# Layer 2's query chain placed among layer 1's last head steps, the end of the slot network among the first scores, later latents in three steps, and the ternary sum read ahead of the additions

## The chip, the cores and the metric

The kernel runs on one core of one Trainium2 chip. A core has TensorE (PE, with its weight loads as PEld), VectorE (DVE), ScalarE (ACT), GpSimd (POOL) and SyncE (SP), which starts the DMAs. The metric is the device time of one execution in microseconds (us); a kernel's time is the median of its runs. TensorE's granted clock has two levels here, shown as 1.00 (2.4 GHz) and 0.50 (1.2 GHz).

## The reference

Four layers, each an attention onto a context of 1444 keys and then a feed-forward network, on 8 batches of 100 tokens of 128 features. Every block is added to `x` through the tanh of a gate. What the change touches is the end of layer 1 (its slot network) and layer 2:

```python
x = x + tanh(g_xattn[1]) * L1_xattn(layernorm(x), ctx, ...)
x = x + tanh(g_ffn[1])   * L1_ffn(layernorm(x), ...)            # slots
x = x + tanh(g_xattn[2]) * L2_xattn(ctx, layernorm(x), mask, ...)
x = x + tanh(g_ffn[2])   * L2_ffn(layernorm(x), ...)            # ternary weights

# L1_ffn: 64 slots; each token's 8 best, softmax, one GRU step of the slots, read back
h = gelu(concat(x, slot_mean) @ w1.T + b1)
logits = (h @ w2.T + b2) / (abs(tau) + 0.1)
alpha = softmax over top 8 of logits, 0 elsewhere
gi = (alpha^T x) / (sum_t alpha + 1e-8)
r, z = sigmoid(gi Wr + S Ur), sigmoid(gi Wz + S Uz)
n = tanh(gi Wn + r * (S Un))
out = (alpha @ (((1 - z) * n + z * S) @ wv.T + bv)) @ wo.T + bo

# L2_xattn: 16 heads of 64; keys = context rows and the latents themselves
xn, ln = layernorm(ctx, gx, bx), layernorm(latents, gl, bl)
q = rmsnorm(ln @ Wq) * scale
k, v = split(concat(xn @ Wkv, ln @ Wkv)); k = rmsnorm(k)
out = softmax(q k^T + mask) v @ Wout + bout

# L2_ffn: weights W become sign(W) * min(round(|W| / mean|W|), 1)
```

## The kernel before

Tokens of a batch lie on 100 partitions. The order of work on every engine is written out by hand: each engine has its own program, and semaphores join them. There is no planner; an instruction runs when those ahead of it in its engine's program are issued and its semaphores are up.

**Layer 1's attention** is an order of units, `attention_order()`, for 16 steps `j` (8 to 15 are layer 1's batches 0 to 7), with 24 exponential units `u` in each. `SLOT_FORWARD` places the slot network of batches 0 to 5 (`EARLY1`) and the preparation of layer 2's first two context stages (`c_centre`, `c_square`, `c_variance`, `c_scale`; `contexts[0]` is `ctxT`, `contexts[1]` is `ctxk`) among the last two steps; its first number is the unit, counted from step 14's start. After the last unit come "sums" and then four "turned" and "taken" pairs, which turn the weighted sums (PE), divide them (DVE), add the two attentions, turn the heads, and project them. Only then is the attention output of batch 7 in `wideB`.

**The stretch between the layers** (from `g = LATE1`, line 1093 on PE, 1584 on ACT, 2447 on DVE) holds two chains. One is the slot network of batches 6 and 7 (`LATE1`): residual and layernorm on DVE, tokens turned, hidden layer, logits, best 8, softmax, slot inputs, gates, candidate, new state, values, outputs, result in `x`. The other is the query chain of layer 2's batch 0: the context turned (`turn_context`, L1014, 13 chunks of 121 rows, the last one the latents `lat`), norms of the keys (`norms`, `late,xkT`, two matmuls of 512 columns), the query (`project_queries`), its squares summed (DVE L2370 and L2371), raised to the power -0.5 on POOL (`invert_norms`, L1801), normalised (`normalise_queries`, L2384), turned (L1030), carried through the key weights into `qeff` (`carry_queries`, 16 matmuls). Layernorms of rows are `rows_mean`, `rows_square`, `rows_variance` (which asks POOL for a power of -0.5, L1768) and `rows_scale` (which waits for it).

**Layer 2** takes 8 batches. Each has a score loop over 13 chunks `c` (the norms of chunk `c+1`, then 4 matmuls `qeff,xkT` into two slots; ACT scales 12 heads of a chunk into `S_all`, L1617, DVE 4, L2521, and DVE keeps the running maximum in `M`, L2536), a turn of the maxima (L1150, L2550), shifts, exponentials, and the weighted sum of the contexts on PE. In that last part DVE adds the exponentials up (`add_probs`, L2439), prepares the context of batch `b+2` together with POOL and ACT, and PE turns and carries the next batch's queries (at `c` 9 and 11). When PE is through (`a2_keys_used`) ACT (L1654) and DVE (L2599, L2600) copy the sums out; the next batch's second score slot needs DVE's copy (`a2_contexts_copied_by_dve`). PSUM use goes by three slots of two banks in the order of `layer2_order()`; `before_fill` makes PE wait until the slot's use before is emptied.

Latents of batches 0 and 1 are made between the layers, those of 2 to 5 at the end of batch 0 and of 6 and 7 at the end of batch 1 (`late_latents`, all on DVE). In batch 6 (`TERNARY`) PE adds up the absolute weights of the ternary layer (slot 1), and `set_ternary` on DVE reads that sum; the next user of slot 1 is the turned query of batch 7.

## Time and profile before

| | |
|---|---|
| median of 3 runs | 2288.28 us (2283.11 to 2296.60) |
| the profiled execution | 2292.27 us |
| its span, first to last instruction | 2290.5 us |
| PE, DVE, ACT, POOL busy | 90%, 69%, 55%, 22% of the span |
| mean granted clock | 0.923 |
| from the last head step to the first norms of the score loop | 997 to 1033 us |
| score loop of batch 0 | 1033 to 1097 us |
| sums of batches 0, 1 and 6 copied out by ACT | 1160, 1289, 1890 us |

In the timeline a row gives start, duration, engine, line, operation, the tiles written and read, and in brackets the idle time ahead and what ended it. Rows of one kind that follow each other are one row with a count, whose duration runs from the first to the last of them.

### The profile page before, as it was taken

How to read it: one execution, taken by the hardware profiler on the slowest of the kernel's cores; microseconds unless marked ns; L12 is line 12 of the kernel's file. 1: busy time of each engine (PE TensorE's matmuls, PEld its weight loads, DVE VectorE, ACT ScalarE, POOL GpSimd, SP SyncE). 2: the span in 40 equal slices, each digit the busy share in tenths (PEclk: the TensorE clock that was granted, in tenths of full speed). 3: DMA queues.
4: the chain of work that ended last, by engine and by line, in shares of the span. 5: the costliest groups of instructions: out<-in, count | busy, mean ns of one | idle time of the engine just before them, and what ended most of it. 6: DMA issues, size and time to landing. Idle time of an engine off the chain costs nothing.

```text
span 2290.5 us, 41959 instructions
## 1 busy us (share of the span) xinstructions
PE 2064.3 (90%) x17008; PEld 1328.2 (58%) x17008; DVE 1573.0 (69%) x2380; ACT 1250.7 (55%) x2539; POOL 507.3 (22%) x195
## 2 busy tenths in 40 slices
PE   3799988999889999869989999999999989968698
PEld 2466666666556666645546555555555554546476
DVE  5666666666676776557778688888888878835621
ACT  1255544455445553428667677778787848422233
POOL 2111110111011110115234243434343515000000
PEclk6699999999989997659899999999999999988799
DMA  6444542334344553200000000000000000025100
GB/s 94 59 78 75 71 56 39 56 57 65 52 57 61 72 69 48 71 1 1 1 14 1 14 1 14 1 14 1 14 1 14 1 1 14 1 59 170 26 1 8
DMA packets 100896, 83.09 MB, mean 36 GB/s; under 512 B 44253, under 2 KB 96350, under 8 KB 100318
## 3 DMA queue, kind: packets, MB, share of 16 engines
q1 hardware_dynamic: 99838, 80.25, 20.8%
q8 instruction: 134, 2.20, 0.4%
q14 instruction: 60, 0.49, 0.1%
q10 hardware_dynamic: 864, 0.15, 0.1%
HBM read 40.63 MB, written 0.41 MB: 18 GB/s over the span
## 4 chain that ended last, share of the span: by engine, by line
PE 56%; DVE 27%; ACT 7%; issue 5%; POOL 2%; DMA 1%; DVEq 0%; ACTq 0%; SPq 0%; POOLq 0%
PE psum L720 54%; DVE M L2536 6%; DVE n L2370 4%; DVE arena L2294 3%; ACT arena L1617 2%; DVE arena L2521 2%; POOL rk L1801 1%; ACT arena L1526 1%; DVE arena L2565 1%; ACT arena L1476 1%; DVE arena L2289 1%; DVE n L2371 1%; PE psum L906 1%; DVE M L2439 1%; ACT arena L1480 1%
## 5 line engine op out<-in xcount | busy, mean ns | idle before, releaser
L1526 ACT ACTIVATE arena<-psum 121x800 f32<-121x800 f32 (+2 forms) x400 | 334.7, 840 | 381.1 <-PE psum L720 379.5
L1801 POOL TENSOR_TENSOR rk<-n,exponents 121x16 f32<-121x16 f32 (+1 forms) x112 | 348.1, 3108 | 440.9 <-DVEq L2372 440.9
L1617 ACT ACTIVATE arena<-psum,rk 121x100 f32<-121x100 f32 (+2 forms) x1248 | 311.3, 363 | 73.6 <-POOL rk L1801 45.9
L2289 DVE CUSTOM_DVE_ANT_0 arena<-psum,arena 100x722 bf16<-100x722 f32 x256 | 225.0, 907 | 141.1 <-PE psum L720 135.5
L720 PE MATMUL psum<-qeff,xkT 128*121 128x400 f32 (+2 forms) x832 | 299.7, 503 | 8.8 <-DVE Psum L2600 7.8
L2294 DVE TENSOR_REDUCE arena<-psum 100x1 f32<-100x722 f32 x256 | 225.3, 906 | 115.1 <-PE psum L720 111.6
L720 PE MATMUL psum<-arena 121*9 121x100 f32 (+3 forms) x6916 | 290.6, 265 | 6.2 <-ACT arena L1739 4.8
L720 PEld LDWEIGHTS psum<-qeff,xkT 128*121 128x121 f32 (+2 forms) x832 | 150.1, 183 | 160.1 <-issue 124.3
L720 PEld LDWEIGHTS psum<-arena 121*9 121x9 f32 (+3 forms) x6916 | 184.5, 99 | 67.5 <-issue 9.5
L720 PE MATMUL psum<-late,xkT 128*121 128x512 f32 (+2 forms) x448 | 218.5, 614 | 2.5 <-DVEq L2526 2.5
L1758 POOL TENSOR_TENSOR qeff<-Psum,arena 128x1444 f32<-128x1444 f32 x16 | 46.9, 2933 | 654.2 <-ACT arena L1476 654.2
L2536 DVE SCALAR_TENSOR_TENSOR M<-arena,kbias,M 121x800 f32<-121x800 f32 (+1 forms) x176 | 178.3, 1049 | 17.6 <-DVE arena L2521 15.8
L2565 DVE TENSOR_TENSOR arena<-arena,mB 121x1600 f32<-121x1600 f32 (+1 forms) x96 | 169.5, 1822 | 3.9 <-DVE xn L2384 1.7
L1642 ACT ACTIVATE arena<-arena,kbias 121x1600 f32<-121x1600 f32 (+1 forms) x88 | 141.6, 1627 | 34.5 <-DVE arena L2565 30.8
L2370 DVE TENSOR_REDUCE n<-Psum 121x16 f32<-121x1024 f32 (+2 forms) x104 | 126.8, 1219 | 27.0 <-ACT Psum L1581 24.3
L720 PEld LDWEIGHTS psum<-late,xkT 128*121 128x121 f32 (+2 forms) x448 | 82.0, 188 | 92.4 <-issue 87.5
L1581 ACT ACTIVATE Psum<-psum 121x1024 f32<-121x1024 f32 (+2 forms) x104 | 111.3, 1070 | 28.1 <-PE psum L720 28.1
L720 PE MATMUL psum<-late,M 96*100 96x361 bf16 (+1 forms) x336 | 96.2, 392 | 30.0 <-issue 14.0
L720 PE MATMUL psum<-arena,M 96*100 96x361 bf16 (+3 forms) x512 | 106.7, 323 | 13.7 <-DVE arena L2294 8.0
L720 PE MATMUL psum<-arena,ctxk 121*128 121x400 f32 (+2 forms) x336 | 112.1, 488 | 2.6 <-ACT arena L1635 1.9
L720 PE MATMUL psum<-arena,identb 121*121 121x400 bf16 (+1 forms) x384 | 102.0, 347 | 10.0 <-DMA M<-arena 4.9
L720 PE MATMUL psum<-arena,ctxT 121*128 121x400 f32 (+1 forms) x288 | 104.5, 515 | 0.0
(534 smaller groups left out, 3078.2 us busy)
## 6 DMA issues: line engine op xcount, KB each, us to landing
ctxT<-in_ctxT SPq DMA_DIRECT2D x17, 722.0 KB, 5.1
late<-arena SPq DMA_DIRECT2D x48, 181.5 KB, 6.2
arena<-arena SPq DMA_DIRECT2D x48, 181.5 KB, 6.5
late<-arena SPq DMA_DIRECT2D x48, 179.5 KB, 7.3
arena<-arena SPq DMA_DIRECT2D x48, 179.5 KB, 6.8
arena<-in_e_W SPq DMA_DIRECT2D x2, 2048.0 KB, 12.9
early<-in_ctxT SPq DMA_DIRECT2D x5, 722.0 KB, 5.6
ctxk<-in_ctx SPq DMA_DIRECT2D x5, 665.5 KB
```

The lines of the kernel that those rows point to most:

```text
L720: return pe.matmul(o, l, r, start=start, stop=stop, skip_group_check=True, **k)
L1526: act.activation(P3[0:r, d % PROBS, :].rearrange("p (a k) -> p a k", a=2), slot(s, r, GROUP), ACT.Exp).then_inc(ring.emptied["act"], 1)
L1581: act.activation(sq[0:rows[c], :].rearrange(pair, a=2), slot(ring.slot_of("norm", b, c), rows[c], BANK), ACT.Square).then_inc(ring.emptied ...
L1617: i = act.activation(S_all[0:r, c, h * T:(h + 1) * T], bank(2 * s + k // 4, r, GROUP)[:, (k % 4) * T:(k % 4 + 1) * T], ACT.Copy, scale=rk[ ...
L1642: act.activation(S_all[0:rows[c], c, :], S_all[0:rows[c], c, :], ACT.Exp, bias=kbias[0:rows[c], b, c:c + 1] if c < NCH else no_bias[0:T, 0 ...
L1758: pool.tensor_tensor(kr, kf, kparts[:, 0, :], ALU.subtract).then_inc(sem("keys_rest"), 1)
L1801: pool.tensor_tensor(rk[0:r, at, :], n2[0:r, at, :], exponents[0:r, 0, :], ALU.pow).then_inc(sem("a2_norms_inverted"), 1)
L2289: i = dve.tensor_tensor_reduce(masked[:, n % 2, :, :], slot(s, T, KQ), mask_rows[:, k0:k0 + 2 * KQ].rearrange("p (a k) -> p a k", a=2), 1. ...
L2294: i = dve.tensor_reduce(top, slot(s, T, KQ), AX.XY, ALU.max)
L2370: link(dve.tensor_reduce(n2[0:r, at, :], squares[0:r, :].rearrange("p (h d) -> p h d", h=H), AX.X, ALU.add))
L2536: i = dve.scalar_tensor_tensor(out=M[0:r, cols], in0=S_all[0:r, c, cols], scalar=bias, in1=M[0:r, cols], op0=ALU.add, op1=ALU.max)
L2565: dve.tensor_tensor(S_all[0:r, c, :], S_all[0:r, c, :], mB[0:r, :], ALU.subtract).then_inc(sem("a2_scores_shifted"), 1)
```

## The change

- In layer 1's last step PE does one step of the query chain after each of the four "turned" units: `turn_context(0, 0)`, `turn_context(0, 1)`, `norms(0, 0)`, `project_queries(0)`. They stood after the attention, between steps of the slots. `context 0 1` comes ahead of the first norm in `layer2_order()`; slots stay the same.
- The latents of batches 0 and 1 are made in three places within the attention: two new entries of `SLOT_FORWARD` at units 44 and 46 (`l_first`, `l_second`), and the last scale, gain and bias right after the copy of the last sums. The scaling of `contexts[1]` (`c_scale` 1, at 44 until now) goes behind the attention.
- Between the layers stay the slots up to `weigh_slots`, and the queries' normalising, turning and carrying. DVE sums the squares of the keys and the queries and scales `contexts[1]` before it takes the logits, and normalises the queries before it weighs the slots.
- The rest of the slots goes into batch 0's score loop, behind chunks 0, 2, 4, 5, 12 on DVE, 0, 2, 7, 9, 11 on PE, and 3, 5, 7, 9 on ACT (`late_slots`). Their tiles move from columns 16000 to 17880 of `arena` to `S_all`'s chunks 10 and 12.
- `late_latents` becomes `centre_latents` (ahead of `offsets`), `centre_again` (behind the additions) and `scale_again` (behind `gain_and_bias`).
- `set_ternary`'s read of the sum becomes `take_ternary`, ahead of the additions.

```diff
@@ tables
-            order = [("context", 0, 0, 0, "act"), ("norm", 0, 0, 1, "act"), ("context", 0, 1, 2, "act"),
+            order = [("context", 0, 0, 0, "act"), ("context", 0, 1, 2, "act"), ("norm", 0, 0, 1, "act"),
...
-                        (42, "c_variance", 1, None), (44, "c_scale", 1, None), (45, "c_bias", 0, None)]
+                        (42, "c_variance", 1, None), (44, "l_first", 0, None), (45, "c_bias", 0, None),
+                        (46, "l_second", 0, None)]
@@ PE
                         m.then_inc(sem("heads_by_pe"), 1)
+                        if j == 2 * B - 1:
+                            first_steps(u)
...
+            def first_steps(u):
+                if u == 0:
+                    turn_context(0, 0)
+                elif u == 1:
+                    pe.wait_ge(sem("stages_by_dve"), STEP["latents_ready"])
+                    turn_context(0, 1)
+                elif u == 2:
+                    pe.wait_ge(sem("late_loaded"), LATE_LOADS)
+                    pe.wait_ge(ring.emptied["act"], ring.emptied_count("context", 0, 0))
+                    norms(0, 0)
+                else:
+                    project_queries(0)
@@ PE, score loop
-                    if c == 0 and b == 0:
-                        pe.wait_ge(sem("late_by_act"), STEP["late_outputs"])
-                        slot_out(g, 4, 6).then_inc(sem("late_by_pe"), 1)
+                    if b == 0:
+                        late_slots(c)
@@ DVE, within the attention
+                elif kind == "l_first":
+                    rows_mean(first, x[:, f0:f1, :], f0, f1)
+                    rows_square(first, first_squares)
+                    rows_variance(first_squares, f0, f1)
+                elif kind == "l_second":
+                    rows_scale(first, f0, f1)
+                    dve.wait_ge(sem("own_values_placed"), B)
+                    rows_mean(latents, first, f0, f1)
+                    rows_square(latents, first_squares)
+                    rows_variance(first_squares, f0, f1)
...
+                        if j == 2 * B - 1:
+                            rows_scale(latents, f0, f1)
+                            gain_rows(latents, f1 - f0)
+                            dve.sem_inc(sem("stages_by_dve"), 1)
@@ DVE, score loop
+            def late_slots(c):
+                sums = bank(6, D, BANK)
+                if c == 0:
+                    dve.wait_ge(sem("late_by_pe"), STEP["late_inputs_psum"])
+                    mean_inputs(g, bank(7, D, g.slots), bank(6, D, g.slots))
+                    dve.sem_inc(sem("late_by_dve"), 1)
+                elif c == 2:
+                    dve.wait_ge(sem("late_by_pe"), STEP["late_gates_psum"])
+                    gate_sum(g, g.reset, sums[:, 0:g.slots], 0)
+                    link(gate_sum(g, g.update, sums[:, g.slots:2 * g.slots], 1))
+                    dve.sem_inc(sem("late_by_dve"), 1)
+                    link(dve.tensor_scalar(g.new, sums[:, 2 * g.slots:3 * g.slots], W["f1bih"][:, 2:3], None, ALU.add))
+                elif c == 4:
+                    dve.wait_ge(sem("late_by_act"), STEP["late_opened"])
+                    candidate(g)
+                    dve.sem_inc(sem("late_by_dve"), 1)
+                elif c == 5:
+                    dve.wait_ge(sem("late_by_act"), STEP["late_new"])
+                    next_state(g)
+                    dve.sem_inc(sem("late_by_dve"), 1)
+                elif c == 12:
+                    dve.wait_ge(sem("late_by_pe"), STEP["late_out_psum"])
+                    slot_residual(g, bank(6, T, 2 * D).unsqueeze(1), 1)
@@ DVE, end of a batch
                 if b > 0:
                     take_output(b - 1)
+                if b == TERNARY:
+                    take_ternary()
...
                 if further:
                     variances(b + 2)
+                if later:
+                    centre_latents(*LATER_LATENTS[b])
                 add_probs(first, second)
...
                 dve.sem_inc(sem("a2_probs_added"), 1)
+                if later:
+                    centre_again(*LATER_LATENTS[b])
                 if further:
                     gain_and_bias(b + 2)
-                if b < len(LATER_LATENTS):
-                    late_latents(*LATER_LATENTS[b])
+                if later:
+                    scale_again(*LATER_LATENTS[b])
```

On PE, at the end of layer 1's last step, one piece of the difference. L906 turns the weighted sums, L909 the heads, `w_o` and `w_bo` project them; L1014 turns the context of layer 2's batch 0, `late,xkT` of 121 rows are the norms of its first chunk:

```order
-L906 MATMUL psum<-ident,arena 100x128 x8
+L906 MATMUL psum<-ident,arena 100x128 x4
+L1014 MATMUL psum<-ident,ctxT 128x121 x8
+L906 MATMUL psum<-ident,arena 100x128 x4
+L1014 MATMUL psum<-ident,ctxT 128x121 x3
+L1014 MATMUL psum<-ident,ctxT 128x113
+L1014 MATMUL psum<-ident,lat 128x100
 L909 MATMUL psum<-ident,arena 128x100
+L720 MATMUL psum<-late,xkT 121x512 x2
 L720 MATMUL psum<-w_o,arena 100x128
 L720 MATMUL psum<-w_bo,ones 100x128
-L1014 MATMUL psum<-ident,ctxT 128x121 x8
```

Twelve turns now stand between the last head's steps and the norms ahead of its projection.

On DVE, behind the additions of batch 0, in the kernel before (L2439 are the additions, L2061 and L2066 variances and offsets of the next but one context, L2071 and L2072 its gain and bias, L2086 and after the latents):

```order
L2439 TENSOR_TENSOR M<-M,arena 121x1600 x2
L2061 TENSOR_SCALAR stat<-stat 128x12
L2066 TENSOR_TENSOR stat<-stat 128x12
L2071 TENSOR_TENSOR early<-early,w_lnxg 128x1536
L2072 TENSOR_TENSOR early<-early,w_lnxb 128x1536
L2086 TENSOR_REDUCE stat<-x 100x4
L2087 TENSOR_SCALAR stat<-stat 100x4
L2088 TENSOR_TENSOR wideA<-x,stat 100x512
```

and in the changed one, where the same operations have the lines L2478, L2081, L2086, L2091 and L2092, and L2106 and after:

```order
L2478 TENSOR_TENSOR M<-M,arena 121x1600 x2
L2081 TENSOR_SCALAR stat<-stat 128x12
L2106 TENSOR_REDUCE stat<-x 100x4
L2107 TENSOR_SCALAR stat<-stat 100x4
L2108 TENSOR_TENSOR wideA<-x,stat 100x512
L2111 TENSOR_TENSOR wideA<-wideA 100x512
L2115 TENSOR_REDUCE stat<-wideA 100x4
L2116 TENSOR_SCALAR stat<-stat 100x4
L2086 TENSOR_TENSOR stat<-stat 128x12
L2122 TENSOR_TENSOR wideA<-wideA,stat 100x512
```

The latents' first centring now stands between variances and offsets, ahead of gain and bias.

On DVE, at the end of batch 6, before (L2434 copies an output, L2408 reads the ternary sum):

```order
L2434 COPY wideB<-psum 100x128
L2439 TENSOR_TENSOR M<-arena 121x1600
L2439 TENSOR_TENSOR M<-M,arena 121x1600 x6
L2408 TENSOR_SCALAR small<-psum 128x2
L2411 TENSOR_SCALAR small<-small 128x2
```

and now (L2445 reads the ternary sum):

```order
L2473 COPY wideB<-psum 100x128
L2445 TENSOR_SCALAR small<-psum 128x2
L2478 TENSOR_TENSOR M<-arena 121x1600
L2478 TENSOR_TENSOR M<-M,arena 121x1600 x6
L2450 TENSOR_SCALAR small<-small 128x2
```

The read moved ahead of seven additions.

## Rows read from the trace of the kernel before

**Rows 1.** Stretch between the layers: PE, PEld, DVE, ACT, POOL busy, then granted clock.

```profile
997.00:1034.00 37.00, 23.00 (x93) 15.07 (x93) 23.50 (x57) 10.17 (x18) 7.89 (x5) 0.55 0.00 0
```

**Rows 2.** Timeline of TensorE between the layers.

```profile
995.60 0.43 PE L909 MATMUL psum<-ident,arena 100*128 100x100 f32 x1 [1.22 <-DVE arena L2334]
...
997.80 1.88 PE L1014 MATMUL psum<-ident,ctxT 121*128 121x121 f32 x8
...
1006.51 3.77 PE L720 MATMUL psum<-late,xkT 128*121 128x512 f32 x4
...
1015.68 3.24 PE L720 MATMUL psum<-late,xkT 128*100 128x512 f32 x4
...
1026.01 1.59 PE L1030 MATMUL psum<-ident,xn 100*128 100x100 f32 x8 [6.25 <-DVEq L2389]
...
1033.34 3.02 PE L720 MATMUL psum<-late,xkT 128*121 128x512 f32 x4
```

**Rows 3.** Timeline of VectorE between the layers.

```profile
998.23 0.48 DVE L2110 SCALAR_TENSOR_TENSOR x<-wideB,gates,x 100x256 f32<-100x256 f32 x1
...
1007.67 0.29 DVE L2115 TENSOR_TENSOR arena<-psum,w_f1b 100x128 f32<-100x128 f32 x1
...
1014.27 1.22 DVE L2370 TENSOR_REDUCE n<-Psum 121x16 f32<-121x1024 f32 x1
...
1024.58 1.23 DVE L2384 TENSOR_TENSOR xn<-psum,rk 100x1024 f32<-100x1024 f32 x1 [1.05 <-POOL rk L1801]
```

**Rows 4.** Timeline of GpSimd's inverted norms: between the layers, in batch 0's exponentials.

```profile
1015.90 2.90 POOL L1801 TENSOR_TENSOR rk<-n,exponents 121x16 f32<-121x16 f32 x1 [7.48 <-DVEq L2372]
...
1116.01 4.53 POOL L1801 TENSOR_TENSOR rk<-n,exponents 121x16 f32<-121x16 f32 x1 [23.18 <-DVEq L2372]
```

**Rows 5.** Four stretches of VectorE with slot inputs, gates, candidate, new state: their sum.

```profile
sum 4.85, DVE 3.96; mean DVE 0.99
```

**Rows 6.** Timeline of VectorE in batch 0's score loop, after chunk 0 and late.

```profile
1043.68 1.22 DVE L2370 TENSOR_REDUCE n<-Psum 121x16 f32<-121x1024 f32 x1 [1.41 <-ACT Psum L1581]
...
1083.86 1.22 DVE L2370 TENSOR_REDUCE n<-Psum 113x16 f32<-113x1024 f32 x1
```

**Rows 7.** Timelines at the end of batch 0: VectorE, ScalarE, VectorE, TensorE, VectorE.

```profile
1151.92 1.76 DVE L2071 TENSOR_TENSOR early<-early,w_lnxg 128x1536 f32<-128x1536 f32 x1 [5.76 <-ACT early L1391]
...
1159.98 0.83 ACT L1654 COPY mB<-psum 128x800 f32<-128x800 f32 x1 [3.59 <-PE psum L720]
...
1167.54 0.99 DVE L2599 COPY mB<-psum 128x800 f32<-128x800 f32 x1
...
1168.95 1.66 PE L720 MATMUL psum<-qeff,xkT 128*121 128x400 f32 x2 [5.79 <-DVE Psum L2600]
...
1229.49 1.17 DVE L2550 TENSOR_REDUCE stat<-psum 100x8 f32<-100x968 f32 x1
```

**Rows 8.** Timelines after batch 1 and after batch 5: ScalarE's copy, VectorE's next maxima.

```profile
1288.66 0.83 ACT L1654 COPY mB<-psum 128x800 f32<-128x800 f32 x1 [3.59 <-PE psum L720]
...
1354.81 1.17 DVE L2550 TENSOR_REDUCE stat<-psum 100x8 f32<-100x968 f32 x1
...
1761.56 0.83 ACT L1654 COPY mB<-psum 128x800 f32<-128x800 f32 x1 [2.98 <-PE psum L720]
...
1823.63 1.17 DVE L2550 TENSOR_REDUCE stat<-psum 100x8 f32<-100x968 f32 x1
```

**Rows 9.** Timelines of the queries turned: TensorE in batch 5, then batch 6's engines.

```profile
1746.98 0.91 PE L1030 MATMUL psum<-ident,xn 100*128 100x100 f32 x8
...
1860.44 0.38 PE L720 MATMUL psum<-small,ones 128*128 128x2 f32 x2
...
1871.82 0.16 DVE L2408 TENSOR_SCALAR small<-psum 128x2 f32<-128x2 f32 x1
...
1872.19 1.57 PE L1030 MATMUL psum<-ident,xn 100*128 100x100 f32 x8 [7.74 <-DVEq L2410]
...
1889.87 0.83 ACT L1654 COPY mB<-psum 128x800 f32<-128x800 f32 x1 [3.59 <-PE psum L720]
```

152 lines of the change are left out of this document (69 added, 83 removed).

## The prediction

> **What bounds the kernel now.** I read the shares first (TensorE busy for 90% of the span), then the busy times and the clock by stretch, then the timelines of the engines where TensorE waits. In most of layer 2 TensorE has next to no idle time, so a change is worth something only where TensorE or the VectorE chain beside it stands still. There are four such places. The largest is the stretch between the layers: TensorE is busy for 23.00 of 37.00 us, at a mean clock of 0.55, mostly 1.2 GHz [rows 1]. Two chains go through it by turns, the slots of batches 6 and 7 and layer 2's first query, and no engine is full (VectorE 23.50). The other three are single waits: 5.79 us at the end of batch 0 until VectorE has copied the sums out [rows 7], the same at the end of batch 1 [rows 8], and 7.74 us in batch 6, where the turned query needs a slot that VectorE empties only behind its additions [rows 9]. From the first norms of the score loop on, batch 0 goes by VectorE: it goes from the squares of one chunk at 1079.41 to the next at 1083.86, 4.45 us, with no idle time in front [rows 6]. So work that the change puts there costs its full length unless something takes it up.
>
> **1. Between the layers.** The head steps are an alternation: TensorE turns, VectorE takes. TensorE waited 1.22 us for VectorE ahead of turning the heads [rows 2]. Into three of the four steps the change puts 8 turns of the context (1.88 us [rows 2]), 5 turns (by the count, 5/8 of it, 1.2) and the norms (3.77 [rows 2]), 6.85 us in all, at the low clock. Bounds for what of it delays the heads: 0 and 6.85. Waits of about 1.1 and 1.2 take up most of the first two, the short step ahead of the projection (0.4) little of the norms: 0.8 + 0 + 3.4 = 4.2, less 0.4 for issue without a wait, 3.8. So the slots' residual starts at 998.2 + 3.8 = 1002.0 instead of 998.23 [rows 3]. The query's projection (3.24 [rows 2]) follows the last head step and hides under VectorE's layernorm of the slots' tokens; it ends at about 1005, where it began at 1015.68.
>
> From there by VectorE: layernorm up to its variance 2.9 us (its six operations followed the residual at 998.23 without a gap), 1004.9; squares of the keys 1.22 + 0.17 and issue, 1.45 [rows 3], 1006.4; tokens scaled, 0.45, 1006.8; squares of the query 1.45, 1008.2. GpSimd takes 2.90 for each inversion [rows 4] and has one queue: keys 1006.4 to 1009.3, query to 1012.2. Beside it the scaling of the second context (1.76, the length of such an operation over the same 1536 columns [rows 7]) ends at 1010.0, the logits come 3.5 us after the tokens, at 1010.3 (before: tokens about 1003.2, logits taken at 1007.67 [rows 3]), and shifting and choosing, 2.2 us, ends at 1012.5. So the query can be normalised at 1012.6 by VectorE's order and 1012.2 by GpSimd's.
>
> The trace shows that GpSimd's inversion is slower, 4.53 instead of 2.90, where VectorE runs a long operation with two inputs in SBUF that began before it [rows 4]; the surplus, 1.63, is about the rest of that one operation (1.82). The query's inversion would be asked for 0.7 us before the context's scaling ends, so I add 0.4 and take 1013.0. That is 11.6 us ahead of 1024.58 [rows 3].
>
> The Trainium skill has this as a rule (SBUF — State Buffer, "Who interferes with whom"): whichever of the two issues first holds the shared ports for its whole instruction and the other blocks. The row agrees for GpSimd coming second. Taken at its word it also stops VectorE's scaling of the context until the keys' inversion ends at 1009.3; the scaling would end 1.1 us later, the choice at 1013.6, and the gain here would be 11.0 instead of 11.6. That half no row confirms: the maxima in the score loop, two inputs in SBUF, run under an inversion at an unchanged 4.45 us a chunk.
>
> From the query turned (1026.01) to the first norms of the loop (1033.34) went 7.33 us [rows 2], in which the slots' values and outputs stood too. Those go: 0 to 2 us, I take 1, from the few small matmuls they are. First scores 12.6 earlier.
>
> **In the loop** VectorE gets the slot steps: inputs, gates, candidate and new state filled stretches of 4.85 us in all [rows 5]; the residual (0.48) was in the loop already and only moves to chunk 12. After chunk 0 VectorE waited 1.41 for ScalarE [rows 6], behind the slots' last matmuls on TensorE, which go to chunk 11. That wait takes up the inputs (about 1.5 of the 4.85). Left: 3.4. ScalarE's small copies and tanhs find it waiting for GpSimd or VectorE, and each of the five hand-overs has at least a chunk between asking and taking, but for the last. Net for the stage: 12.6 - 3.4 = **9.2 us**. Bounds: 5 if each hand-over costs a wait like the 1.41 on three of them, 14 if the clock rises (below).
> The latents of batches 0 and 1 go into VectorE's idle time of the last attention step, where it waited for TensorE's units; the last part (three operations, 1.4 us) delays the first taking by 0.3, which stands under the 8 turns: nothing.
>
> **2. End of batch 0.** ScalarE copied the sums at 1159.98, VectorE reached its copy only at 1167.54, and TensorE's second score slot waited 5.79 and then ran at the low clock [rows 7]. Before that VectorE stood for 5.76 at the gain, waiting for ScalarE, and then made the latents, some 12 us from 1155.5 to 1167.5 [rows 7]. Moved forward, 3.3 us of them go under GpSimd's inversion of the deviations and 4.0 into the 5.76; what stays behind the gain is three operations, 2.2 us, to about 1158. That is 2 us before 1159.98. So the stall goes whole. Its price I take from the next stretch: copy to next maxima was 1229.49 - 1159.98 = 69.51 us [rows 7] and, after batch 5, where nothing stalls, 1823.63 - 1761.56 = 62.07 [rows 8]. **7.4 us**; bounds 5.8 (the wait alone) and 7.5. The offsets come up to 0.9 later than now; ScalarE is at the query's copy then, so at most a few tenths reach its scaling, and its next task waited longer for TensorE than that.
>
> **3. End of batch 1.** Same, with two rows of latents: 1354.81 - 1288.66 = 66.15 against 62.07 [rows 8], **4.1 us**; bounds 2.0 and 4.1.
>
> **4. Batch 6.** The turned query can go where the queue ahead of it ends, 1872.19 - 7.74 = 1864.45 [rows 9]. In batch 5 it went from there to ScalarE's copy in 1761.56 - 1746.98 = 14.58 [rows 8, 9]. So the copy comes at 1879.0 instead of 1889.87: **10.9 us**, 7.7 for the wait and 3.1 for the low clock behind it. The new wait: VectorE reads the sum ahead of its additions, and TensorE has it only at 1860.44 + 0.38 [rows 9], so VectorE stands for some 2.1 us and ends the additions, 1871.7 now, at 1874.2. TensorE needs them for its last column sums at 1878. The ternary weights (some 3.9 us) end at 1878.1, just ahead of the copy at 1879.0. Bounds: 7.7 and 10.9.
>
> **Sum:** 9.2 + 7.4 + 4.1 + 10.9 = 31.6 us, 2292.3 - 31.6 = 2260.7 for the profiled execution. That one lies 4.0 above the median of the runs, 2288.28; so **2257** for the median. Lower ends together: 5 + 5.8 + 2.0 + 7.7 = 20.5, giving 2268; upper: 14 + 7.5 + 4.1 + 10.9 = 36.5, giving 2252.
>
> **Rivals.**
> A. *The clock rises among the head steps.* Norms, projection and the query's projection now stand together, 8 us of wide matmuls almost without a gap, where the trace has them apart at 1.2 GHz. At the high clock the norms would take half of 3.77 and the chain shortens by 1.5 to 2; a kept clock at batch 0's maxima adds up to 3. About 2253. Against it: the clock stood at 0.50 there through units as dense. 15%.
> B. *The hand-overs cost.* The slot steps in the loop make VectorE, which sets the pace, wait for TensorE and ScalarE, 1.4 us each on three to five: 5 to 7 us given back, 2263. The inserted slot matmuls on TensorE, near its own limit, speak for it; the chunk between asking and taking against. 15%.
> C. *Batch 6 gains only its wait,* because the additions or the ternary weights, 0.8 us ahead of the copy by my sum, end last: 2260. 7%.
> D. *It doesn't move the end:* the query still waits for the slots' logits ahead of it on VectorE, and the 3.8 us by which the heads come later grow to the full 6.85 and more, while the three stalls turn into new ones; gain under 11 us, 2279. 4%.
> E. *Slower.* VectorE's added waits leave TensorE idle in batch 0's loop, its clock falls, and the loop goes by TensorE at 1.2 GHz: norms 3.77 and scores some 6, about 9.8 us a chunk instead of 4.45. From seven chunks on the 31.6 are lost; with all thirteen 2257 + 69 = 2326. Against it: the loop has idle times of tenths only. 2%.
> The forecast itself has the rest, 57%.
>
> **Range and chances.** 2257 with its bounds is 2252 to 2268; single runs lay between 2283.1 and 2296.6, so some 5 us more on each side for the measurement: 2246 to 2272. A difference of 0.5% (11.4 us, about what a measurement of this kernel can tell) means below 2276.8 for faster. Forecast, A, B and C lie there, D mostly within 0.5%, E above: 0.93, 0.05, 0.02.
>
> **What would show it.** The query normalised about 11.6 us nearer to the first head step; the first norms of the loop some 12.6 earlier; scores of chunks 3 to 12 at 4.4 to 4.5 us with single steps longer; TensorE's waits on the copy after batches 0 and 1 gone, and the stretch from copy to maxima at 62.1 after both; in batch 6 a wait of 2 us on VectorE and none of 7.7 on TensorE. The prediction is wrong if the loop takes over 62 us plus 3.4, or if the clock stays at 1.2 GHz past chunk 1.

## The result and the profile after

The changed kernel takes **2257.69 us** (median, 2252.36 to 2265.75), the kernel before in the same comparison 2290.54. The ratio is 0.9868 with a 95% interval of 0.9837 to 0.9898, which is 30.2 us less; the two medians lie 32.9 apart. A second comparison gave 2255.58 us and 0.9867 (0.9841 to 0.9894). The forecast was 2257 from a sum of 31.6 us.

Six marks cut the profiled execution (2254.78 us, span 2253.0) into stretches that can be laid beside the kernel before: TensorE's first turn of the last heads, and VectorE's first maxima of batches 0, 1, 2, 6 and 7.

| stretch, us | before | after | difference | forecast |
|---|---|---|---|---|
| start to first head turn | 991.31 | 985.92 | -5.4 | 0 |
| first head turn to batch 0's maxima | 105.72 | 94.56 | -11.2 | -9.2 |
| batch 0's to batch 1's maxima | 132.46 | 124.99 | -7.5 | -7.4 |
| batch 1's to batch 2's | 125.32 | 121.19 | -4.1 | -4.1 |
| batch 2's to batch 6's, four gaps | 468.82 | 468.90 | +0.1 | 0 |
| batch 6's to batch 7's | 128.31 | 117.37 | -10.9 | -10.9 |
| batch 7's to the end | 338.56 | 340.07 | +1.5 | 0 |

The first two marks of the kernel before, and then the second of the changed kernel (the first one stands further down):

```profile
991.31 1.09 PE L906 MATMUL psum<-ident,arena 128*100 128x128 f32 x4 [0.77 <-DVE arena L2315]
1097.03 1.17 DVE L2550 TENSOR_REDUCE stat<-psum 100x8 f32<-100x968 f32 x1
```

```profile
1080.48 1.17 DVE L2595 TENSOR_REDUCE stat<-psum 100x8 f32<-100x968 f32 x1
```

The four terms of the forecast come to 33.7 us between these marks, against a sum of 31.6. The last row is code that the change doesn't touch. Nor does it touch the first row up to its last 7 us, where the latents' steps begin (978.87 us in the changed kernel, where the one before has the scaling of `contexts[1]` at 983.95). By stretch, with PE, PEld, DVE, ACT and POOL busy and then the granted clock, the kernel before had this ahead of the heads:

```profile
800.00:900.00 100.00, 93.70 (x1229) 65.24 (x1228) 69.29 (x115) 47.97 (x61) 8.81 (x5) 0.88 0.41 53
```

and the changed kernel this:

```profile
800.00:900.00 100.00, 91.88 (x1353) 64.13 (x1356) 75.83 (x123) 52.80 (x66) 9.09 (x6) 1.00 0.46 60
```

The two windows hold almost the same program text, which met a clock of 0.88 and of 1.00: from one VectorE operation to the same later one it took 100.3 us before (800.2 to 900.5) and 91.8 us in the changed kernel (804.6 to 896.3). Over the profiled executions of this study the first head turn came between 983.59 and 999.66 us (991.31 to 994.63 in the three without the change between the layers), and the stretch behind batch 7's maxima took 338.40 to 343.60 (338.56 to 343.60 in these three). That is why a single execution moves by 5 us or more, and why the readings below go from mark to mark.

**Between the layers**, TensorE's timeline of the changed kernel (it answers [rows 2]):

```profile
985.92 0.64 PE L906 MATMUL psum<-ident,arena 128*100 128x128 f32 x4 [0.70 <-DVE arena L2348]
986.40 0.99 PE L1014 MATMUL psum<-ident,ctxT 121*128 121x121 f32 x8
...
990.11 1.90 PE L720 MATMUL psum<-late,xkT 128*121 128x512 f32 x4
...
997.97 0.39 PE L741 MATMUL psum<-ident,wideB 100*128 100x100 f32 x2 [3.45 <-DVEq L2494]
...
1005.56 1.59 PE L1030 MATMUL psum<-ident,xn 100*128 100x100 f32 x8 [4.42 <-DVEq L2426]
1008.17 3.74 PE L720 MATMUL psum<-xnT,late 64*128 64x100 f32 x32 [1.02 <-ACT xnT L1587]
1011.84 3.77 PE L720 MATMUL psum<-late,xkT 128*121 128x512 f32 x4
```

The turned context (0.99) and the norms (1.90) run at half their earlier durations: the clock stood at its upper level, 2.4 GHz, in the head steps, and had fallen to 1.2 GHz for the turned queries (1.59), the carried ones (3.74) and the loop's first norms (3.77). (The context has 13 turns there, 8 and then 5, where the text on the change counts twelve.) The chain that releases the queries, on GpSimd and then on VectorE:

```profile
997.48 6.61 POOL L1821 TENSOR_TENSOR rk<-n,exponents 121x16 f32<-121x16 f32 x2 [0.88 <-DVEq L2409]
```

```profile
992.99 0.48 DVE L2130 SCALAR_TENSOR_TENSOR x<-wideB,gates,x 100x256 f32<-100x256 f32 x1
...
999.57 1.76 DVE L2097 TENSOR_TENSOR ctxk<-ctxk,stat 128x1536 f32<-128x1536 f32 x1
...
1004.12 1.23 DVE L2421 TENSOR_TENSOR xn<-psum,rk 100x1024 f32<-100x1024 f32 x1 [0.47 <-POOL rk L1821]
...
1016.70 1.22 DVE L2407 TENSOR_REDUCE n<-Psum 121x16 f32<-121x1024 f32 x1 [6.16 <-ACT Psum L1607]
```

The queries are normalised 18.20 us after the first head turn, where it was 33.27 [rows 3]; what VectorE waited for is GpSimd, two inversions in a row.

**End of batch 0** (answers [rows 7]), ScalarE's copy and VectorE, which copies its half at once and is at batch 1's maxima 62.03 us after the copy:

```profile
1143.44 0.83 ACT L1674 COPY mB<-psum 128x800 f32<-128x800 f32 x1 [3.59 <-PE psum L720]
```

```profile
1143.52 0.99 DVE L2650 COPY mB<-psum 128x800 f32<-128x800 f32 x1 [1.95 <-PE psum L720]
...
1205.47 1.17 DVE L2595 TENSOR_REDUCE stat<-psum 100x8 f32<-100x968 f32 x1
```

After batch 1 (answers [rows 8]) it goes from ScalarE's copy at 1264.63 to the maxima at 1326.66, again 62.03 us.

**Batch 6** (answers [rows 9]): VectorE reads the ternary sum ahead of its additions and waits 1.72 us for it; TensorE turns the queries without a wait, 14.57 us ahead of ScalarE's copy; the ternary weights (the four operations from 1849.13) end 0.9 us ahead of that copy:

```profile
1832.80 0.16 DVE L2445 TENSOR_SCALAR small<-psum 128x2 f32<-128x2 f32 x1 [1.72 <-PE psum L720]
...
1849.13 0.88 DVE L2458 TENSOR_SCALAR scaled_proj<-late,w_f2lnw 128x128 f32<-128x128 f32 x4
1850.89 0.99 DVE L2650 COPY mB<-psum 128x800 f32<-128x800 f32 x1 [0.88 <-PE psum L720]
```

```profile
1836.31 0.91 PE L1030 MATMUL psum<-ident,xn 100*128 100x100 f32 x8
```

```profile
1850.88 0.83 ACT L1674 COPY mB<-psum 128x800 f32<-128x800 f32 x1 [3.59 <-PE psum L720]
```

### The profile page after: what moved, and what is told of

It is laid out like the page before. It is cut to its first block, busy times and chain, and to the rows that moved or that the text cites. A ratio compares the mean times of both kernels' runs of the same rounds, so it can differ in the third digit from the quotient of the medians.

```text
span 2253.0 us, 41958 instructions
## 1 busy us (share of the span) xinstructions
PE 2038.4 (90%) x17008; PEld 1314.8 (58%) x17008; DVE 1572.7 (70%) x2380; ACT 1249.2 (55%) x2539; POOL 508.9 (23%) x195
## 4 chain that ended last, share of the span: by engine, by line
PE 60%; DVE 24%; ACT 7%; issue 6%; POOL 1%; DMA 1%; DVEq 0%; ACTq 0%; SPq 0%; POOLq 0%
PE psum L720 57%; DVE M L2582 6%; DVE n L2407 4%; DVE arena L2327 3%; ACT arena L1635 2%; DVE arena L2567 2%; POOL rk L1821 1%; ACT arena L1542 1%; ACT arena L1492 1%; DVE arena L2322 1%; DVE n L2408 1%; ACT arena L1496 1%; PE psum L906 1%; ACT arena L1729 1%; DVE arena L2721 1%
```

## The experiments

### One part at a time

The ternary read alone, in the kernel before:

```diff
                 if b > 0:
                     take_output(b - 1)
+                if b == TERNARY:
+                    take_ternary()
                 further = b + 2 < B
```

> The kernel before with one part of the change: in batch 6 VectorE reads the ternary sum ahead of the additions. Theory (the prediction's term for batch 6): 10.9 us less than the kernel before, a ratio of 0.9952; VectorE waits some 2 us for the sum, the 7.74 us wait of TensorE is gone, and ScalarE's copy at the batch's end stands 14.6 us behind the turned queries. Rival (only the wait goes, and the copies wait for late additions in its place): 7.7 us, 0.9966, with the copy at 17 to 18 us behind the turned queries. Nothing else moves: batches 0 and 1 keep 69.5 and 66.2 us from ScalarE's copy to the next maxima.

Measured: ratio 0.9955 (0.9932 to 0.9978). From batch 6's to batch 7's maxima 117.41 us instead of 128.31, **10.9 less**, all other gaps within 0.03 of before. VectorE and then TensorE there:

```profile
1864.31 0.16 DVE L2408 TENSOR_SCALAR small<-psum 128x2 f32<-128x2 f32 x1 [2.08 <-PE psum L720]
```

```profile
1867.82 0.91 PE L1030 MATMUL psum<-ident,xn 100*128 100x100 f32 x8
```

The wait of 2.1 us that the prediction put on VectorE is there, and ScalarE's copy follows 14.58 us behind the turn, at 1882.40. Rival C (only the wait goes) falls. By time alone the interval holds both 0.9952 and the rival's 0.9966; it is the marks that decide.

The late latents in three steps alone, in the kernel before:

```diff
+                if later:
+                    centre_again(*LATER_LATENTS[b])
                 if further:
                     gain_and_bias(b + 2)
-                if b < len(LATER_LATENTS):
-                    late_latents(*LATER_LATENTS[b])
+                if later:
+                    scale_again(*LATER_LATENTS[b])
```

(and `centre_latents` ahead of the second lot of additions)

> The kernel before with one part of the change: the later latents are normalised in three steps instead of one block. Theory: copy to next maxima falls to 62.1 us after batch 0 (from 69.51) and after batch 1 (from 66.15), 11.5 us in all, ratio 0.9950. Rival (the steps wait for GpSimd's inversions inside the additions, so that the additions end late): the copies themselves come later, and 5 to 8 us are left, 0.9965 to 0.9978. Batch 6 keeps its 7.7 us wait of TensorE.

Measured: ratio 0.9960 (0.9937 to 0.9982). ScalarE's copies at 1161.09 and 1282.34 are followed by the maxima at 1223.18 and 1344.79: 62.09 and 62.45 us, so **7.4 and 3.7 us** less. The rival's late copies don't show: the first comes 1.1 us later, the distance by which this execution ran later at the first maxima too (1098.19 for 1097.03).

The stretch between the layers and batch 0's loop alone, that is the changed kernel with the two other parts undone:

```diff
-                if b == TERNARY:
-                    take_ternary()
...
-                if later:
-                    centre_again(*LATER_LATENTS[b])
...
-                if later:
-                    scale_again(*LATER_LATENTS[b])
+                if b < len(LATER_LATENTS):
+                    late_latents(*LATER_LATENTS[b])
```

> The changed kernel with the other two parts undone, so only the stretch between the layers and batch 0's score loop differ from the kernel before. The prediction's own sum: 9.2 us less, ratio 0.9960. The profiled execution of the changed kernel showed 11.2 us less from the first turn of the last heads to batch 0's first maxima, with TensorE's granted clock at its upper level in the head steps: if that is the change's own doing, the clock is at 1.00 in these steps here too and the gain is 11 us (0.9951). If it was that one execution's, the steps may stand at 0.50 and the gain is 6 to 9 us (0.9961 to 0.9974). The first latents are among this part, so batches 0 and 1 keep their late maxima.

Measured: ratio 0.9952 (0.9929 to 0.9974), and 92.91 us from the first head turn to batch 0's maxima, **12.8 less** than before. The clock was at 1.00 in the head steps again, and this time also in the loop's first norms (1.98 instead of 3.77). Another 1.7 us came behind the maxima (130.72 instead of 132.46), where the low stretch was shorter. The three parts took 0.45, 0.40 and 0.48% alone, 1.33 together, and the whole change 1.32. Each of the three has an interval of some 0.2% either way, so they add up within some 0.4%, and nothing shows that one lives on another. By the marks the parts alone are 10.9, 11.1 and 14.5 us, 36.5 in all, where the changed kernel's first profile has 33.7. The 2.8 us more lie in the third part, whose execution had the higher clock in the loop's first norms and behind the maxima.

### What the head steps give, and the clock among them

The four steps behind the last head again:

```diff
-                        if j == 2 * B - 1:
-                            first_steps(u)
...
             attention()
+            for u in range(4):
+                first_steps(u)
```

> The changed kernel with the four steps (two context turns, the norms of chunk 0, the queries projected) issued behind the last head's own steps again instead of between them. It adds 4.5 to 5.7 us of TensorE work behind the heads at the upper clock, up to 11 us at the lower one. The prediction's view (they take gaps of TensorE that cost nothing): slower than the changed kernel by 3 to 4 us if the clock stays at its upper level, by 7 to 9 us if it falls among the heads for want of this work. Rival (the steps gave nothing, since GpSimd's inversions and the slots' chain set the loop's start): within 1 us of the changed kernel. Beside the kernel before: ratio 0.988 to 0.991, by the rival 0.9868.

Measured: ratio 0.9892 (0.9866 to 0.9918); the queries are normalised 22.78 us after the first head turn instead of 18.20, the maxima of batch 0 come at 98.93 instead of 94.56. That is 4.4 us to the changed kernel's first profile. Its second profile below, in which the clock fell ahead of the heads at the same place as here, has 18.76 and 95.26: like beside like the steps among the heads are worth **3.7 us** to the maxima. So the rival (nothing) falls by the marks; by time it doesn't, since the interval holds the changed kernel's 0.9868. The other half of the theory fails: the clock did stay low, and it cost 3.7 to 4.4 us and not 7 to 9. By stretch, from 13.9 us ahead of the first head turn, this kernel:

```profile
969.60:983.50 13.90, 13.29 (x129) 8.62 (x128) 6.26 (x17) 4.84 (x6) 2.54 (x3) 0.50 0.00 0
983.50:986.60 3.10, 1.92 (x8) 1.32 (x8) 1.94 (x7) 0.00 (x0) 0.00 (x0) 0.50 0.00 0
986.60:992.10 5.50, 3.87 (x16) 2.82 (x15) 2.92 (x10) 0.00 (x0) 0.00 (x0) 0.50 0.01 3
```

and the changed kernel in a second profiled execution:

> The changed kernel itself once more, to see which parts of its trace repeat. Expected the same in every execution: 18.2 us from the first head turn to the normalised queries (18.8 where the clock rises only after that turn), the waits of TensorE at batch 0's maxima of 1.53 and 1.28 us, 121.2 us from batch 1's to batch 2's maxima and 117.2 to 117.5 us from batch 6's to batch 7's. Expected to vary, if it is a matter of phase: where the clock stands at the first head turn, and whether it falls at batch 0's maxima (119.6 or 125.0 us to batch 1's). If instead both repeat exactly, they are the kernel's own.

```profile
974.90:988.80 13.90, 13.28 (x129) 8.61 (x128) 6.26 (x17) 4.84 (x6) 2.54 (x3) 0.50 0.00 0
988.80:991.90 3.10, 3.02 (x15) 3.00 (x16) 1.93 (x7) 0.28 (x1) 0.00 (x0) 0.50 0.00 0
991.90:997.40 5.50, 4.79 (x20) 2.55 (x19) 2.50 (x8) 2.41 (x4) 0.00 (x0) 0.99 0.00 0
```

The first rows are alike (TensorE busy for 13.3 of 13.9 us at 0.50). Then TensorE is busy for 1.92 us of 3.10 without the steps and for 3.02 with them, and behind that the clock is at 0.50 or at 0.99. Of the fourteen profiled executions, the ten with the steps among the heads had the upper clock within 3.5 us of the first head turn, and the four without (the kernel before, the first two experiments, this one) stayed at 0.50 for 13 us and more. So the added matmuls bring the clock up where it is still low: it rose 3 us after the turn in six executions with them, and not in this one nor in three of kernels without the change there. In four of the ten, among them the changed kernel's first profile, it had risen a microsecond ahead of the first head turn, before any added step; what decided that is the place where it had fallen, 14.6 to 15.0 us ahead of the turn instead of 13.9 to 14.1, before the first operation that the change touches. That the clock was up for the inserted steps in the changed kernel's first profile is thus luck and not the change's doing. It is worth 0.6 us: normalised at 18.20 us in that profile, 18.76 in this one, batch 0's maxima at 94.56 and 95.26. The rest repeats: 125.09, 121.23 and 117.41 us for the three gaps. My expectation that the fall at batch 0's maxima would vary did not come true here. And the wait of 1.28 us that I expected there is 0.45 in both profiles of the changed kernel; it is 1.28 where the clock is still up.

### Batch 0's maxima

In the changed kernel TensorE waits 1.53 us between the two turned halves of the maxima, and the clock falls:

```profile
1077.88 1.03 PE L1166 MATMUL psum<-ident,M 121*100 121x121 f32 x8 [0.34 <-DVE M L2582]
1080.45 1.85 PE L1166 MATMUL psum<-ident,M 121*100 121x121 f32 x8 [1.53 <-DVEq L2592]
```

VectorE's residual of the slots stands in that wait. Moved behind the maxima:

```diff
-                elif c == 12:
+                elif c == 13:
                     dve.wait_ge(sem("late_by_pe"), STEP["late_out_psum"])
...
                 if b > 0:
                     divide_values(b - 1)
+                else:
+                    late_slots(13)
```

> The changed kernel with the slots' residual of VectorE (0.48 us) behind the first maxima of batch 0 instead of ahead of them. In the changed kernel VectorE comes to the maxima 94.56 us after the first turn of the last heads, TensorE waits 1.53 us there for VectorE's last column maxima, the granted clock falls to 0.50 for about 12 us at that place, and it is 124.99 us from there to batch 1's maxima. Theory: the maxima come 0.6 us earlier and the residual hides in VectorE's 4.81 us wait that follows. If the clock falls because of that 1.53 us wait, it may stay up with 0.9 us left of it: then 119.6 us from maxima to maxima, as the kernel with the steps behind the heads showed. Rival: where the clock falls depends on where its wait falls by a fraction of a microsecond, so the 124.99 us may stay or go whatever the wait's length.

Measured: maxima at 94.07 us, 0.5 earlier, and **119.61 us** to batch 1's instead of 124.99; the second turn after a shorter wait at the upper clock:

```profile
1086.69 1.03 PE L1166 MATMUL psum<-ident,M 121*100 121x121 f32 x8 [1.01 <-DVEq L2592]
```

The ratio is 0.9845 (0.9823 to 0.9868), an interval that overlaps the changed kernel's. The wait filled with matmuls that nobody reads:

```diff
                     filled(m)
+                    if b == 0 and half == 0:
+                        fill_time(7, 3)
```

(`fill_time(at, n)` issues n products of the identity with 512 columns of a weight into bank `at`)

> The changed kernel with three matmuls of 512 columns, 0.47 us each at the upper clock, whose result nobody reads, between the two halves of batch 0's turned maxima, where TensorE waits 1.53 us. Theory (the wait is what lets the clock fall): the clock stays at 1.00 through the maxima, 119.6 us from batch 0's maxima to batch 1's instead of 124.99, and the whole 5 us faster than the changed kernel. Rival (the clock falls by the phase of what went before): it falls all the same, and the time is that of the changed kernel or up to 0.5 us more.

Measured: 120.04 us to batch 1's maxima, the clock at 1.00, ratio 0.9844 (0.9818 to 0.9871). A product turned out as two instructions, 0.92 us, so three of them overfilled the wait by 0.9 us. Together: with the wait of 1.53 us the clock fell in six of seven executions that had it (the kernel with the steps behind the heads kept it, 119.60 us), with 1.01 us or none in none of four. It fell ahead of the second half in the two profiles of the changed kernel, and 2.9 to 4.8 us behind the first maxima in the four others, after a further wait of 1.28 us. The three profiles without the change between the layers have waits of 2.08 us ahead of the first half and 0.81 us ahead of the second, and the clock fell in all three, ahead of the second. So the wait decides, but not alone. A low stretch there costs up to 5.5 us (125.09 for 119.60).

### The queries' chain

```diff
-            sum_key_squares(0, 0)
+            sum_query_squares(0)
             rows_scale(g.tokens, g.b0, g.b1)
             dve.sem_inc(sem("late_by_dve"), 1)
-            sum_query_squares(0)
-            scale(1)
+            sum_key_squares(0, 0)
+            normalise_queries(0)
...
-            invert_norms(rows[0], 0, 1)
-            invert_norms(T, 2, 2)
+            invert_norms(T, 2, 1)
+            invert_norms(rows[0], 0, 2)
```

(`scale(1)` follows the slots' weights, and the counts that ScalarE and VectorE wait for follow the new order)

> The changed kernel with the query's squares summed and inverted ahead of chunk 0's key squares, the queries normalised ahead of the slots' logits, and the scaling of the next context behind the slots. In the changed kernel GpSimd inverts both in one stretch of 6.61 us that ends as the queries are normalised, 18.20 us after the first head turn. Theory (this stretch sets the start): the queries are normalised 3.0 to 3.5 us earlier, the first norms of the loop stand at 22.5 us instead of 25.92, and batch 0's maxima 3 us earlier. Rival (the slots' chain on the same engines sets it): normalised at 17 us or later, and under 1 us gained.

Measured: normalised at **15.25** us instead of 18.20, as forecast, but the first norms only at 23.83 (forecast 22.5) and the maxima at 92.18, 2.4 earlier; ratio 0.9847 (0.9819 to 0.9875). The clock rose only 3 us after the first head turn here; beside the changed kernel's second profile, which has that too, the queries are 3.5 us and the maxima 3.1 us earlier (18.76 and 95.26 there). TensorE got its turned queries late, since ScalarE's queue had the slots' exponentials in front, which now waited for VectorE:

```profile
1004.53 0.31 ACT L1621 ACTIVATE arena<-arena 100x128 f32<-100x128 f32 x1 [2.92 <-DVEq L2501]
1004.75 0.91 ACT L1587 ACTIVATE xnT<-psum,small 128x800 f32<-128x800 f32 x1
```

With the scaling of the context gone from beside them, GpSimd's two inversions took 6.11 us instead of 6.61: the 0.4 that the prediction added for it was 0.5.

The clock behind the heads, first overfilled (`fill_time(4, 7)` ahead of the turned tokens, `fill_time(4, 9)` ahead of the turned queries):

> The changed kernel with matmuls that nobody reads in TensorE's two long waits between the layers: 7 ahead of the turned tokens (3.45 us wait) and 9 ahead of the turned queries (4.42 us wait). Theory: the clock stays at 1.00 from the heads to the score loop; the queries are normalised when they were (GpSimd and VectorE set that), but the turned queries take 0.9 us instead of 1.59, the carried 2.0 instead of 3.74 and the first norms 2.0 instead of 3.77, so batch 0's maxima come 3.5 to 4 us earlier. Rival (the clock falls later instead, inside the loop): no gain or up to 3 us slower. If the clock is low to begin with, the added matmuls take twice as long and delay the queries by 3 to 4 us.

Measured: the clock stayed up (turned 0.85, carried 2.03, first norms 1.98 us), but the added 6.2 and 8.0 us (the next text has 6.5 and 8.3, worked out at 0.92 each) held the tokens and the queries back: first norms at 28.97 us, maxima at 95.81, ratio 0.9869 (0.9831 to 0.9906). That was my mistake in the length of a product. With 3 and 4 of them:

> The kernel with TensorE's waits between the layers filled, with fewer added matmuls. Each of them turned out as two instructions, 0.92 us at the upper clock, so the run before it added 6.5 and 8.3 us into waits of 3.45 and 4.42 us; now 3 of them stand ahead of the turned tokens (2.8 us) and 4 ahead of the turned queries (3.7 us). Theory: the queries are normalised as in the changed kernel (18.2 us after the first head turn, 18.8 where the clock rises only after it), turned, carried and first norms run at 0.85, 2.03 and 1.98 us as in the overfilled kernel, against 1.59, 3.74 and 3.77: batch 0's maxima stand at 91.0 us instead of 94.56. Rival: with less work added the clock falls all the same, and the maxima stay at 94 to 95.5 us.

```profile
1014.16 0.91 PE L1030 MATMUL psum<-ident,xn 100*128 100x100 f32 x8 [1.53 <-DVEq L2432]
1016.08 2.03 PE L720 MATMUL psum<-xnT,late 64*128 64x100 f32 x32 [1.02 <-ACT xnT L1593]
1018.04 1.98 PE L720 MATMUL psum<-late,xkT 128*121 128x512 f32 x4
```

Measured: maxima at **90.97** us, the 91.0 of the theory, ratio 0.9832 (0.9793 to 0.9870). The queries were normalised at 18.79, as where the clock rises late, so that beside the second profile (95.26) this is 4.3 us and not the 3.6 forecast: that 91.0 was hit so closely is in part luck. At the maxima the clock fell for 7 us (122.91 to batch 1's).

### Together

```diff
                         i.then_inc(sem("heads_by_dve"), 1)
+                        if j == 2 * B - 1 and u == layer + 1:
+                            scale(1)
```

and ScalarE's copy of the turned queries ahead of the exponentials, the query first, the residual behind, `fill_time` 3, 1 and 1 times.

> The changed kernel with all that gained: query squares first, the next context scaled in VectorE's 2.0 us wait among the last heads, ScalarE's copy of the turned queries ahead of the slots' exponentials (in the kernel with the query first TensorE waited 1.88 us for it), the slots' residual behind batch 0's maxima, and one to three added matmuls in each of TensorE's waits. Theory: queries normalised at 15.2 us after the first head turn, first norms at 20.5 to 21.5 us instead of 25.92, batch 0's maxima at 86 to 88 us instead of 94.56, 119.6 us to batch 1's maxima instead of 124.99: 12 us less than the changed kernel where its clock falls at the maxima, 7 where it doesn't; ratio 0.980 to 0.983 beside the kernel before. Rival (VectorE is the bound of batch 0's loop and of its start, so an earlier query only waits): maxima at 90 to 92 us.

Measured: normalised at 14.71 us, first norms at 20.04, maxima at **87.33**, 119.60 us to batch 1's. That is 12.6 us less than the changed kernel's first profile on these two stretches, which like this one has the clock up in the head steps. The whole, though, showed 2252.14 us, ratio 0.9847 (0.9819 to 0.9875), beside 2255.58 for the changed kernel in the same comparison: 3.4 us, with single executions from 2244.54 to 2259.41. The intervals of the two overlap widely, so by time alone this kernel isn't shown to be faster, and the ratio of 0.980 to 0.983 that I forecast is not what the median shows (the interval reaches down to 0.9819).

The last kernel gives the gain and the bias of the next context to GpSimd and loads ScalarE's exponentials early:

```diff
             invert_norms(rows[0], 0, 2)
+            gain_and_bias(1)
...
-            link(dve.tensor_tensor(contexts[1], contexts[1], bc(W["lnxg"][:, :], ks, 1), ALU.mult))
...
-            link(dve.tensor_tensor(contexts[1], contexts[1], bc(W["lnxb"][:, :], ks, 1), ALU.add))
...
+            act.activation(warm[:, :], no_bias[0:1, 0:1], ACT.Exp)
             carry(0)
```

> The kernel that has all together, with two edits more. The gain and bias of the next context (two steps of 1.76 us on VectorE, which end at the moment the loop's first norms are summed, 1.6 us after their squares are ready) go to GpSimd behind its inversions of the queries' and chunk 0's norms, where it waits some 8 us; two steps of 128x1536 took GpSimd 3.4 and 3.5 us elsewhere in this kernel. And ScalarE loads its table of exponentials ahead of the copy of the turned queries, 1.28 us that delayed the slots' weights. Theory: first norms unchanged at 20.0 us after the first head turn, VectorE's first sum of the loop 1.6 us earlier, batch 0's maxima at 85.5 to 86 us instead of 87.33. Rival (GpSimd's steps run into chunk 1's inversion or slow VectorE's small steps): the maxima at 87 us or later. The whole: ratio 0.979 to 0.984, the time of a single execution varying by some 5 us either way with the clock in the layers before.

Measured: first norms at 20.63 us but batch 0's maxima at 88.77, **1.4 later**, 0.6 of it from the clock, which rose only after the first head turn. The rival holds. GpSimd, then VectorE, and last the same two VectorE operations in the kernel before this one:

```profile
1008.78 3.60 POOL L1816 TENSOR_TENSOR ctxk<-ctxk,w_lnxg 128x1536 f32<-128x1536 f32 x1
1012.46 3.44 POOL L1818 TENSOR_TENSOR ctxk<-ctxk,w_lnxb 128x1536 f32<-128x1536 f32 x1
```

```profile
1008.78 0.29 DVE L2162 TENSOR_TENSOR arena<-arena 100x128 f32<-100x128 f32 x1
1009.11 3.42 DVE L2163 TENSOR_TENSOR arena<-arena,stat 100x128 f32<-100x128 f32 x1
1012.97 3.08 DVE L2166 TENSOR_TENSOR arena<-arena 100x128 f32<-100x128 f32 x1 [0.43 <-ACT arena L1599]
...
1017.04 1.22 DVE L2420 TENSOR_REDUCE n<-Psum 121x16 f32<-121x1024 f32 x1
```

```profile
1003.54 0.29 DVE L2161 TENSOR_TENSOR arena<-arena,stat 100x128 f32<-100x128 f32 x1
1005.16 0.29 DVE L2164 TENSOR_TENSOR arena<-arena 100x128 f32<-100x128 f32 x1 [1.32 <-ACT arena L1599]
```

A VectorE operation of 0.29 us took 3.42 and another 3.08, each ending 0.15 us behind GpSimd's. The first sum of the loop stands 26.6 us after the first head turn (24.8 in the kernel before this). Still, the whole is the fastest measured: **2247.74 us**, ratio 0.9812 (0.9785 to 0.9839), whose interval lies just below the changed kernel's 0.9841 to 0.9894 and just touches that of its first comparison, 0.9837 to 0.9898. As its trace is behind the kernel before it in the place in which they differ, I take the two for samples of one level; no run shows that they are. The mean of their 12 executions is 2249.4 us, that of the changed kernel's 10 is 2257.3: some 8 us, of the 11 to 13 that the marks show. These executions come from three comparisons, in which the kernel before had medians of 2290.54, 2287.18 and 2289.86, so that the 8 us are good to a few us only, and how they divide between the clock and the earlier queries is known from the marks alone. Which of the two is the better one stays open by time; by the trace it is the first.

## The prediction, point by point

**The time came out right, and three of the four terms by their own steps.** The time is partly luck: by the marks the terms come to 33.7 us instead of 31.6, and by the ratio it is 30.2. End of batch 0: forecast 7.4, measured 7.5. End of batch 1: 4.1 and 4.1 (3.7 alone). Batch 6: 10.9 and 10.9, with the new wait of VectorE at 1.7 to 2.1 us (forecast 2.1), the copy 14.6 us behind the turn (14.58) and 0.9 us of room for the ternary weights (0.8). What made these terms good is that they were priced as whole stretches, mark to mark, against a place where nothing stalls.

**Between the layers the net was near (9.2; 11.2 and 10.5 in two profiles), out of two terms that were off in opposite directions.**

- *The heads 3.8 us later.* They came 0.15 later (the slots' residual stands 7.07 us after the first head turn, 6.92 before), and 0.7 later (7.62) in the second profile. The step that failed is the length of the inserted work, taken at the low clock, 6.85 us. In the first profile it ran at the upper clock, 0.99, 0.8 and 1.90 us. In the second the 8 turns still took 1.82 us, and only the rest (0.82 and 1.91) ran at the upper one: 4.55 us in all, which delayed the residual by 0.5 beside the kernel with the steps behind the heads (7.12). So the waits took in nearly all of it in both. What the norms would have cost there at their 3.77 us no run shows. Rival A had the rise of the clock, at 15%, and argued against itself with "units as dense"; but the first head steps without added work are not dense, 1.92 us of 3.10. Its mechanism is shown in the second profile, not in the first, in which the clock was up before the inserted work began. The latents' last part delayed the first taking by 0.7 us and not 0.3 (from the end of the first turn, 986.56, to 987.26; 0.04 in the kernel before), and the 8 turns did not cover that: in the kernel with the steps behind the heads, which has the latents there and no turns of the context, the second turn of the heads came 2.18 us after the first, and in the kernel before 1.98, both at the low clock.
- *The queries 11.6 us nearer*: 15.1 nearer (14.5 in the second profile), nearly all of the difference for that reason: from the residual to the normalised queries it was 11.1 us, forecast 11.0. GpSimd's surplus was 0.5 for the 0.4 taken.
- *First norms 12.6 earlier*: 16.1.
- *The loop 3.4 us longer*: 4.95 (from the first norms to the maxima 68.64 us, 63.69 before). The slot steps cost what was forecast: VectorE's sums, from the second on, stand at 1022.80, 1027.25, 1032.84, 1037.28, 1042.85 and 1048.38, so steps of 4.45 and of 5.5 to 5.6, 3.6 us more in all. The slot steps are 3.0 of that; one wait grew by 0.35 us just behind ScalarE's opening of the gates (VectorE's scaling at 1039.28 waits 0.57, elsewhere 0.22), and 0.2 is spread over the rest. Chunk 0 was as forecast: the inputs took the place of the residual and of the 1.41 us wait (6.10 us from the first sum to the second, 6.23 before). Two things were left out. The residual, which I had called a mere move, had stood in front of that wait and cost 0.7 at chunk 12 (9.45 us from the last sum to the maxima, 8.73 before). And the first norms ran wholly at 1.2 GHz (3.77 instead of 3.02), 0.75 more. The prediction called itself wrong if the loop took over 62 us plus 3.4. From the first norms to the maxima it took 68.64, so in this term that sign came true, though the 62 had not been the loop's length before either, by the same marks 63.69.

Rival B (hand-overs cost 5 to 7 us) did not happen: one wait grew by 0.35 us, and the loop came out 1.5 us dearer mainly for the two other reasons. A's second half, a kept clock at batch 0's maxima, was not there in either profile of the changed kernel, and was when TensorE's wait was shortened. C, D and E did not happen; the loop never went to 1.2 GHz past chunk 0.

The Trainium skill's rule on the shared ports (SBUF — State Buffer, "Who interferes with whom": the one that issues first holds them for its whole instruction, the other blocks; the page says this of the two-port modes, and of a VectorE instruction with two inputs in SBUF that it contends with a GpSimd instruction that reads SBUF) was taken in the prediction for GpSimd coming second only. The last experiment shows the other half: VectorE came 0.33 us after GpSimd's 128x1536 step and took 3.42 us for 0.29. That holds for such a step. Under GpSimd's inversions, 16 columns, the trace does not agree with the rule. The case for which the prediction gave both sums is in the changed kernel's rows: VectorE's scaling of the context (128x1536, two inputs in SBUF) came at 999.57, 2.1 us after GpSimd had begun its inversions (997.48 to 1004.09), and took 1.76 us, its length alone. VectorE's maxima kept theirs too (2.01 us for two, from 1025.20, inside an inversion of 2.90 us from 1024.43). So for this change the sum by the row (11.6) was the right one to use, and for the last experiment the rule.

## What to carry to other kernels

Price a stall as a stretch from mark to mark against an undisturbed repetition of the same code: that took in the low clock behind the wait, and three such terms came out within 0.1 us. Work put into TensorE's gaps has to be priced at both clock levels, because the work itself can bring the clock up. Where the clock moves by itself from one execution to the next, compare marks only between executions in which it rose at the same place: that was worth 0.7 us here, a fifth of what was measured. And work taken out of a slow engine's chain should be looked for in the queue of the next engine, as the exponentials ahead of the turned queries showed. Check the length of an inserted instruction in a row before filling a wait with it, and keep large GpSimd steps away from VectorE's small ones.

## What the hardware showed that I had not expected

- The clock fell 14 to 15 us ahead of the last head turns in every profile, each time some 2 us behind the end of a wait of 2.0 us of TensorE for ScalarE, and then stayed at 0.50 through a stretch in which TensorE was busy for 13.3 of 13.9 us (the two profiles with rows above).
- With a wait of 1.53 us between the halves of batch 0's maxima it fell in six executions of seven, in four of them only after a further wait of 1.28; with waits of 1.01 and 1.28 in the one that had them it did not.
- VectorE's operations of 0.29 us became 3.42 and 3.08 us beside GpSimd's steps of 128x1536, while VectorE's own step of 128x1536 kept its 1.76 us beside GpSimd's inversion of 121x16.
- The way up to the first head turn, of which the change touches only the last 7 us, took 983.6 to 999.7 us. Two microseconds by edit are far below what a few executions tell; only the marks showed them.
